# Expert logits with the gate weights stationary, and a reordered opening of a four-part transformer kernel on TensorE

## The edit

- The gate weights' high and low parts lie side by side in one tile, gws (64 columns). The logits are computed transposed: gws is stationary, and 512 tokens move. XThi goes against both parts, XTlo against the high part alone; rows 0 to 31 and 32 to 63 of the bank hold two sums. ACT copies them to SBUF, PE transposes them back behind two key tiles, and DVE adds the two.
- The small loads are issued by ACT's queue instead of SyncE's, with a semaphore of their own for cols; the order of the gates and the tails changes. The Exp table is loaded at the start, and Tanh comes later.
- The statistics of batch 0 come behind the first maximum on DVE.
- ACT makes the high parts of the first two expert weights before key block 1, POOL their low parts behind the last xln. The squares of the first tile's keys have four buffers; two come before the combine weights, two behind, and all four sums on DVE behind them.
- The second transposition of the hidden state comes after key tile 5, not 7. The wait for all key copies stands behind the combine transposes.
- PE multiplies a tile of zeros (bfloat16, 512 columns) nine times at the start.

```diff
@@ -112,8 +112,9 @@
         nmax = place("nmax", [P, TILES])
         rsum = place("rsum", [P, TILES])
         gwraw = place("gwraw", [P, KT, EXPERTS])
-        gwhi = place("gwhi", [P, KT, EXPERTS], F32R)
-        gwlo = place("gwlo", [P, KT, EXPERTS], F32R)
+        gws = place("gws", [P, KT, 2 * EXPERTS], F32R)
+        gwhi, gwlo = gws[:, :, 0:EXPERTS], gws[:, :, EXPERTS:2 * EXPERTS]
+        zeros = place("zeros", [P, 512], BF16)
         R = top[0]
         q0 = place("q0", [P, TOK], at=phat)
@@ -144,6 +145,7 @@
         combT = place("combT", [EXPERTS, TOK], at=o + 4608)
         left = place("left", [P, TILES, EXPERTS], at=o + 8704)
         combR = place("combR", [P, TILES, GROUP, 32], at=o + 9728)
+        lgT = place("lgT", [2 * EXPERTS, TOK], at=o + 9728)
         CE = place("CE", [P, GROUPS, TOK], at=phat)
         whi = [place(f"whi{t}", [P, MW], F32R, at=R + 3072 * t) for t in range(PARTS)]
@@ -153,6 +155,7 @@
         hidhi = [place(f"hidhi{h}", [P, HALF], F32R, at=R + 26624 + 2048 * h) for h in range(2)]
         hidlo = [place(f"hidlo{h}", [P, HALF], F32R, at=R + 30720 + 2048 * h) for h in range(2)]
         ksq = place("ksq", [P, 4 * HD], at=lnat)
+        ksq0 = [place(f"ksq0{c}", [P, 4 * HD], at=lnat + 2048 * c) for c in range(4)]
         wraw = [place(f"wraw{t}", [P, MW], at=R + 37888 + 3072 * t) for t in range(PARTS)]
         wv = place("wv", [P, HEADS, CDIM], at=R + 47104)
...
@@ -325,10 +328,6 @@
             sp.dma_start(w0[:], w0_d).then_inc(ld_w0, 16)
             for h in range(2):
                 sp.dma_start(ctxT[:, tile_cols(h, HALF)], ctxT_d[:, tile_cols(h, HALF)]).then_inc(ld_ctxT[h], 16)
-            sp.dma_start(cols[:, 0:TAIL], cols_d).then_inc(ld_small, 16)
-            sp.dma_start(cols[0:FFR, TAIL:NCOLS], tailg_d).then_inc(ld_small, 16)
-            sp.dma_start(cols[FFR:2 * FFR, TAIL:NCOLS], tailu_d).then_inc(ld_small, 16)
-            sp.dma_start(gates[:], gates_d.partition_broadcast(P)).then_inc(ld_small, 16)
             for h in range(2):
                 c = slice(h * HTILES, (h + 1) * HTILES)
                 sp.dma_start(x[:, c, :], x_d.rearrange("(t p) d -> p t d", p=P)[:, c, :]).then_inc(ld_x[h], 16)
@@ -419,6 +418,7 @@
             nc.gpsimd.memset(ident[:], 0.0).then_inc(pool_own, 1)
             nc.gpsimd.memset(mhalf[:], -0.5).then_inc(const, 1)
             nc.gpsimd.memset(ones[:], 1.0).then_inc(const, 1)
+            nc.gpsimd.memset(zeros[:].bitcast(F32), 0.0).then_inc(const, 1)
             pool.wait_ge(pool_own, 1)
             nc.gpsimd.affine_select(out=ident[:], in_=ident[:], compare_op=ALU.not_equal, fill=1.0, base=0,
                                     pattern=[[-1, P]], channel_multiplier=1).then_inc(const, 1)
@@ -479,15 +479,23 @@
                     if not (last and t > 0):
                         split_low(it + 2, (t + 2) % PARTS)
+            def first_squares(c):
+                pool.wait_ge(keys_out_ok, 8 * c + 1)
+                kv = kraw[:, 0, c * 512:(c + 1) * 512]
+                nc.gpsimd.tensor_tensor(ksq0[c][:], kv, kv, ALU.mult).then_inc(k_squared, 1)
+            pool.wait_ge(ln_out, 16)
+            for t in range(2):
+                split_low(t, t)
             pool.wait_ge(xt_tr, 4)
-            for c in range(4):
-                if c == 2:
-                    for t in range(2):
-                        split_low(t, t)
-                pool.wait_ge(keys_out_ok, 8 * c + 1)
-                key_squares(0, c, first=c == 0)
-                if c:
-                    key_scale(0, c - 1)
+            for c in range(2):
+                first_squares(c)
+            pool.wait_ge(comb_ok, 1)
+            for c in range(2, 4):
+                first_squares(c)
+            for c in range(3):
+                pool.wait_ge(k_sum_eps, c + 1)
+                key_scale(0, c)
             with pool.Fori(0, GROUPS - 1) as m:
                 moe_pool(m)
             moe_pool(GROUPS - 1, last=True)
@@ -574,15 +582,20 @@
         @block.scalar
         def _(s):
             act_ = nc.scalar.activation
+            s.dma_start(cols[:, 0:TAIL], cols_d).then_inc(ld_cols, 16)
+            s.dma_start(gates[:], gates_d.partition_broadcast(P)).then_inc(ld_small, 16)
+            s.dma_start(cols[0:FFR, TAIL:NCOLS], tailg_d).then_inc(ld_small, 16)
+            s.dma_start(cols[FFR:2 * FFR, TAIL:NCOLS], tailu_d).then_inc(ld_small, 16)
+            s.wait_ge(const, 2)
+            act_(table_out[:], ones[:], ACT.Exp).then_inc(exp_early, 1)
             for h in range(2):
                 s.wait_ge(ld_ctxT[h], 16)
             act_(ctxThi[:], ctxT[:], ACT.Copy).then_inc(ctx_wk_hi, 1)
-            s.wait_ge(ld_small, 64)
+            s.wait_ge(ld_cols, 16)
             for h in range(2):
                 s.wait_ge(proj, 2 * h + 1)
                 act_(q0[:, tile_cols(h, HALF)], bank[h][:], ACT.Identity, bias=cols[:, BQ:BQ + 1]).then_inc(q0_out, 1)
-            act_(tg[:], gates[:], ACT.Tanh).then_inc(tanh_ok, 1)
             def key_weights_high(ck):
                 s.wait_ge(ld_k[ck // 2], 16)
...
@@ -617,11 +632,6 @@
                     s.wait_ge(xt_tr, 2 * k + kt + 1)
                     act_(XThi[:, kt, tile_cols(half, HALF)], bank[banks[kt]][:], ACT.Copy).then_inc(xt_hi, 1)
-            keys_out(1, range(4), 4)
-            xt_high(0, (0, 1), 0)
-            keys_out(1, range(4, TILES), 4)
-            xt_high(1, (2, 3), 1)
             def split_first(t):
                 s.wait_ge(w_ld[t], 16)
                 act_(whi[t][:], wraw[t][:], ACT.Copy).then_inc(w_hi, 1)
@@ -629,9 +639,18 @@
             s.wait_ge(ctx_wk_lo, 5)
             for t in range(2):
                 split_first(t)
+            keys_out(1, range(4), 4)
+            xt_high(0, (0, 1), 0)
+            keys_out(1, range(4, 6), 4)
+            xt_high(1, (2, 3), 1)
+            keys_out(1, range(6, TILES), 4)
+            for h in range(2):
+                s.wait_ge(logits, h + 1)
+                act_(lgT[:, tile_cols(h, HALF)], bank[h][0:2 * EXPERTS, :], ACT.Copy).then_inc(lgT_out, 1)
+            keys_out(2, range(3), 4)
             s.wait_ge(lg_sub, 1)
             act_(lg[:], lg[:], ACT.Exp).then_inc(lg_exp, 1)
-            keys_out(2, range(TILES), 4)
+            keys_out(2, range(3, TILES), 4)
             act_(table_out[:], ones[:], ACT.Silu).then_inc(silu_early, 1)
             keys_out(3, range(TILES), 4)
             for h in range(2):
@@ -827,30 +846,31 @@
                     c = tile_cols(half, HALF)
                     V.tensor_tensor(XTlo[:, kt, c], bank[banks[kt]][:], f32(XThi[:, kt, c]), ALU.subtract).then_inc(xt_lo, 1)
-            def key_sums(m, c):
+            def key_sums(m, c, squares=ksq):
+                if squares is not ksq and c:
+                    v.wait_ge(k_sum_eps, c)
                 v.wait_ge(k_squared, m * 4 + c + 1)
-                V.tensor_reduce(kst[:], ksq[:].rearrange("p (h d) -> p h d", d=HD), AX.X, ALU.add).then_inc(k_summed, 1)
+                V.tensor_reduce(kst[:], squares[:].rearrange("p (h d) -> p h d", d=HD), AX.X, ALU.add).then_inc(k_summed, 1)
                 v.wait_ge(k_summed, m * 4 + c + 1)
                 V.tensor_scalar(kss[:, bass.ds(m, 1), c * 4:(c + 1) * 4].rearrange("p a b -> p (a b)"), kst[:],
                                 HD * EPS, None, ALU.add).then_inc(k_sum_eps, 1)
-            v.wait_ge(ld_small, 64)
+            v.wait_ge(ld_cols, 16)
             step(V.scalar_tensor_tensor(out=gain[:], in0=cols[:, GQ:GQ + 1], scalar=float(HD) ** 0.5,
                                         in1=cols[:, GK:GK + 1], op0=ALU.mult, op1=ALU.mult))
             for h in range(2):
                 v.wait_ge(proj, 2 * h + 2)
                 V.tensor_scalar(k0[:, tile_cols(h, HALF)], bank[2 + h][:], cols[:, BK:BK + 1], None, ALU.add).then_inc(k0_out, 1)
-            v.wait_ge(ld_x[0], 16)
-            v.wait_ge(ld_x[1], 16)
-            ln_stats(0)
             for b in range(BATCH):
                 v.wait_ge(energy, b + 1)
                 V.tensor_reduce(nmax[:, 2 * b:2 * b + 2], bank[4 + b][:].rearrange("p (i m) -> p i m", i=2), AX.X, ALU.max,
                                 negate=True).then_inc(a_max, 1)
-                if b:
-                    ln_stats(2 * b)
+                if b == 0:
+                    v.wait_ge(ld_x[0], 16)
+                    v.wait_ge(ld_x[1], 16)
+                ln_stats(2 * b)
             def normalise(b):
@@ -878,24 +898,23 @@
                 if b == BATCH - 2:
                     add_mix(0)
             v.wait_ge(ld_gw, 16)
-            step(V.tensor_copy(gwhi[:], gwraw[:]))
-            settle()
-            V.tensor_tensor(gwlo[:], gwraw[:], f32(gwhi[:]), ALU.subtract).then_inc(gate_split, 1)
+            step(V.tensor_copy(gwhi, gwraw[:]))
+            settle()
+            V.tensor_tensor(gwlo, gwraw[:], f32(gwhi), ALU.subtract).then_inc(gate_split, 1)
             for b in range(1, BATCH):
                 add_mix(b)
                 ln_apply(4 + b - 1, 2 * b - 2)
```

(55 more changed lines are left out.)

## What the kernel has to compute

```python
x = x + tanh(g_xattn[0]) * mix(layernorm(x), ctx)          # softmax(q k^T) over 256 tokens, mixes x
h = layernorm(x)
logits = h @ gate_weight.T                                 # 1024 tokens x 32 experts
probs = softmax(logits)
top_vals, top_idx = top_k(probs, 8)
...                                                        # keep until the cumulated share is 0.8, renormalise
combine = sum(one_hot(top_idx, 32) * rw[..., None])        # 1024 x 32
for e in range(32):
    g, u = split(h @ gate_up[e].T)
    out += (silu(g) * u) @ down[e].T * combine[:, e]
x = x + tanh(g_ffn[0]) * out
x = x + tanh(g_xattn[1]) * cross_attention(layernorm(x), ctx)   # 16 heads, keys from ctx @ Wk, rms-normed
x = x + tanh(g_ffn[1]) * ffn(layernorm(x))
```

## The kernel as it stood

| what | before |
|---|---|
| median time of 3 runs | 581.56 us (580.98 to 582.7) |
| the profiled execution, its own time | 583.1 us |
| its span | 581.3 us |
| PE busy | 559.1 us (96%) |
| DVE busy | 441.6 us (76%) |
| ACT busy | 317.4 us (55%) |
| POOL busy | 313.4 us (54%) |
| chain that ended last, share of PE | 90% |
| mean granted TensorE clock | 0.987 |

### One profiled run, no edit

How to read it: one execution, slowest core, us unless ns; L and a number is a source line. 1 busy time by engine, 2 the same in 40 slices (tenths; PEclk the granted TensorE clock), 3 DMA queues, 4 the chain that set the end, 5 groups by cost and what they waited for, 6 DMA issues and landing times.

```text
span 581.3 us, 9520 instructions
## 1 busy us (share of the span) xinstructions
PE 559.1 (96%) x3108; PEld 476.8 (82%) x3108; DVE 441.6 (76%) x897; ACT 317.4 (55%) x694; POOL 313.4 (54%) x306
## 2 busy tenths in 40 slices
PE   6999999999999999997799999999999999989996
PEld 4788788888888888875699999989999988877885
DVE  2877487878888788748788788878899999846543
ACT  3865533333334333335677777767777777753432
POOL 3434365756657566304566666756677788621000
PEclk9997999999999999999899999999999999999998
DMA  7700331221212210000012222211111111110001
GB/s 225 302 2 0 78 114 66 80 72 45 90 65 79 68 49 27 0 10 19 30 60 81 79 78 82 81 55 57 55 55 55 52 50 45 38 43 12 1 14 59
DMA packets 24867, 35.99 MB, mean 62 GB/s; under 512 B 3101, under 2 KB 20061, under 8 KB 24573
## 3 DMA queue, kind: packets, MB, share of 16 engines
q1 hardware_dynamic: 24828, 35.51, 18.7%
HBM read 25.93 MB, written 1.18 MB: 47 GB/s over the span
## 4 chain that ended last, share of the span: by engine, by line
PE 90%; ACT 3%; DVE 3%; DMA 1%; issue 1%; SPq 1%; POOL 1%; DVEq 0%; ACTq 0%
PE bank L275 26%; PE bank L276 25%; PE bank L277 25%; PE bank L1378 5%; PE bank L1352 2%; PE bank L1335 2%; DMA x<-in_x 1%; PE bank L1308 1%; PE bank L1204 1%; PE bank L1314 1%; ACT kraw L596 1%; PE bank L1230 1%; ACT A L604 1%; POOL ctxlo L512 0%; DVE qlo L1026 0%
## 5 line engine op out<-in xcount | busy, mean ns | idle before, releaser
L651 ACT ACTIVATE hidhi<-hid 128x512 fp32r<-128x512 f32 x48 | 30.3, 632 | 117.9 <-DVE hid L955 107.3
L713 ACT ACTIVATE Pm<-bank,nbias,qsc 128x256 f32<-128x256 f32 x128 | 72.2, 580 | 40.1 <-DVE nbias L1040 40.1
L525 POOL TENSOR_TENSOR Pm<-Pm,prec 128x512 f32<-128x512 f32 x64 | 66.6, 1041 | 46.0 <-DVE nbias L1040 27.9
L458 POOL TENSOR_TENSOR wlo<-wraw,whi 128x768 fp32r<-128x768 f32 x24 | 44.1, 1839 | 71.0 <-ACT whi L657 71.0
L951 DVE TENSOR_TENSOR act<-act,CE 128x512 f32<-128x512 f32 x48 | 65.7, 1368 | 17.7 <-ACT act L645 17.7
L275 PE MATMUL bank<-XThi,wlo 128*128 128x512 f32 x192 | 74.8, 389 | 0.0
L277 PE MATMUL bank<-XTlo,whi 128*128 128x512 f32 x192 | 74.7, 389 | 0.0
L276 PE MATMUL bank<-XThi,whi 128*128 128x512 f32 x192 | 74.7, 389 | 0.0
L470 POOL TENSOR_TENSOR ksq<-kraw 128x512 f32 (+1 forms) x32 | 44.2, 1380 | 14.3 <-DVE kss L835 9.5
L1036 DVE TENSOR_REDUCE smax<-bank 128x2 f32<-128x512 f32 x64 | 43.8, 685 | 8.9 <-PE bank L277 8.7
L517 POOL TENSOR_TENSOR qsc<-qss,mhalf 128x4 f32<-128x4 f32 x32 | 33.6, 1050 | 29.8 <-DVE qss L1032 29.5
(11 more groups left out here) (187 smaller groups left out, 1646.2 us busy)
## 6 DMA issues: line engine op xcount, KB each, us to landing
wraw<-in_moe SPq DMA_DIRECT2D x24, 384.0 KB, 3.0
wqraw<-in_wq SPq DMA_DIRECT2D x32, 128.0 KB, 2.3
phhi<-PHhi SPq DMA_DIRECT2D x32, 128.0 KB, 2.0
phlo<-PHlo SPq DMA_DIRECT2D x32, 128.0 KB, 2.1
CE<-combine SPq DMA_DIRECT2D x7, 512.0 KB
wo<-in_wo SPq DMA_DIRECT2D x1, 2048.0 KB, 13.7
wff<-in_wff SPq DMA_DIRECT2D x10, 192.0 KB, 2.8
x<-in_x SPq DMA_DIRECT2D x2, 512.0 KB, 5.7
```

The source lines that it names most:

```text
L458: nc.gpsimd.tensor_tensor(wlo[t][:], wraw[t][:], f32(whi[t][:]), ALU.subtract).then_inc(w_lo, 1)
L525: nc.gpsimd.tensor_tensor(pm, pm, prec[par][:, b, :].unsqueeze(2).broadcast_to([P, 2, SEQ]), ALU.mult).then_inc(s_norm, 1)
L713: act_(Pm[par][:, b, i, :], bank[4 + b][:, tile_cols(i, SEQ)], ACT.Exp, bias=nbias[:, b, i:i + 1], scale=qsc[par][:, 2 * b + i:2 * b + i + ...
```

## A guess before measuring

TensorE was taken to bound the stretch from the first key tiles to the experts. From 581.6 us, 5.7 for that stretch and 1.7 for the opening came off, giving 574.2 us; range 571.0 to 577.5 us.

## Timing with the edit

Change in run time: -1.3%.

The kernel after the change takes 574.4 us (median of 4 runs, 573.55 to 574.91), against 582.1 us for the kernel before (median of 4 runs, 580.98 to 582.7): a ratio of 0.9869, with a 95% interval of 0.9853 to 0.9884, 7.7 us less.

A forecast was written before the change was run, and what follows sets the result against it.

The forecast's parts named there:

- TensorE bounds this stretch, and time taken off reaches the end: First key tiles to experts: TensorE busy almost without a gap, so time taken off it there should reach the end.
- Logits and transposes back: 4.0 us less: Logits on TensorE: 6.7 us of narrow matmuls become 8 wide ones (1.9) plus 8 transposes (0.87), 4.0 us less.
- The key matmuls behind at full clock: 1.9 us: Behind the logits: if the clock stays up, nine key matmuls taking twice as long give back about 1.9 us.
- No wait for the last key copy: 0.5 to 0.7 us: Combine transposes, starting at 60.38 us, no longer wait for the last key copy: another 0.5 to 0.7 us.
- The routing on DVE then holds TensorE for a little, stretch gain 5.7 us: Before combine transposes: TensorE there at about 54.0 us, routing ends near 55.0; a little waiting, stretch gain 5.7 us.
- Opening: 1.7 us, by zeros on TensorE, an earlier issue of x and statistics behind the first maximum: Opening: zeros raise the clock earlier, x issues 2.4 us sooner, statistics free the first maximum; 1.7 us taken, not 3.
- The four key sums fit behind the first products: After the routing: the four key sums fit behind the first gate and up products; no separate size given.
- Slower by a clock that falls in the wait for the routing: TensorE idles for routing, clock falls, some 20 us of experts at half speed: about 10 us back, 584 us; chance 0.03.

## Looking back

### Why the prediction was right

The prediction said 574.2 us; 574.4 us was measured, against 582.1 us before. Main cause: the logits. As 48 matmuls with 32 moving columns they kept TensorE for 6.71 us and pulled its granted clock to 0.50, at which the key matmuls behind them ran. As 8 matmuls with 512 columns they take 1.86 us and the clock stays at 1.00. With the narrow form put back alone, the time from the first mixed x to the first expert product rose from 30.57 to 36.41 us, 5.84 us, and the kernel took 578.88 us; with the new form alone put into the kernel before, it took 577.34 against 581.39 us.

- *TensorE bounds this stretch, and time taken off reaches the end.* Right. 7.55 us were gained up to the first expert product, and the spans differ by 8.2. With wide matmuls of zeros added ahead of the logits, 4.72 us longer in this stretch, the kernel took 578.99 us.
- *Logits and transposes back: 4.0 us less.* Right, 4.21: 6.71 less 1.86 and 0.64. I had put all of it down to columns. Part of it is the clock: the pitch of the narrow matmuls doubled from 0.11 to 0.21 us before they ended, 6.7 us where 48 times 0.11 would be 5.3. So the fall cost about 1.4 us among the logits already.
- *The key matmuls behind at full clock: 1.9 us.* Right: 13.12 us for 48 became 12.10 less the 0.64 of the transposes between, 1.66 us. With wide matmuls of zeros filling the same time as the narrow logits the clock stayed at 1.00, while TensorE was equally busy by the profile's count; so it is the narrow matmuls that lose it, not the stretch's length. That stretch was 1.12 us shorter than with narrow logits, but the medians were the same (578.99 and 578.88 us), so these runs don't show that the gain by the clock reaches the end.
- *No wait for the last key copy: 0.5 to 0.7 us.* Right, 0.68 us.
- *The routing on DVE then holds TensorE for a little, stretch gain 5.7 us.* Wrong: the stretch gained 6.59 us, and TensorE never waited; the weights were ready 0.49 us before it came to them. I carried the routing over at its old length plus 0.5 us. Without the added step it became 0.95 us shorter, because the change also moves POOL's splits and squares out of its way: two DVE operations went from 0.70 and 1.09 us to 0.42 each, and the long ones had ended 0.27 and 0.28 us behind a POOL instruction beside them. With POOL kept busy during the routing, four operations took 0.88 to 1.15 us, the combine weights came late and the kernel took 577.66 us. The subtraction that took 0.70 us before kept 0.42 there, so when POOL delays an operation is only partly known.
- *Opening: 1.7 us, by zeros on TensorE, an earlier issue of x and statistics behind the first maximum.* Mis-sized: 0.96 us, and 1.4 us in three other executions with the same opening. The zeros did what I counted on (projections 6.00 to 4.22 us; without the zeros the first mixed x comes 2.0 us later and the kernel takes 575.81 us). What I had too large is the landing of x: issued 2.4 us sooner it landed only 0.5 to 0.7 us sooner (12.00 to 12.19 us against 12.69). In two of these, and with the small loads put back on SyncE (24.13 us), x held the opening, which ended 11.5 to 11.6 us behind its landing; before, it ended 12.5 us behind it. In the profiled execution of the kernel after, the projections held it instead: the second half of ctxT landed at 5.63 us in place of 4.6, so they started 1.16 us later. With the small loads put back they started at 4.75 us; whether x or the small loads on ACT's queue delay ctxT was not isolated.
- *The four key sums fit behind the first products.* Right: the first product of combine weights and activation starts on DVE at 56.94 us, directly behind the last sum, and TensorE shows no gap in its first 20 us of expert products.
- *Slower by a clock that falls in the wait for the routing.* It didn't happen, as there was no wait. Where TensorE did wait for the routing, idle for 2.46 us in one piece (POOL kept busy), the clock stayed at 1.00; a longer wait was not tried.

The two misses, 0.9 us too little for the stretch and 0.7 too much for the opening (0.3 by the other executions), offset each other, so the total is better than its terms, and that is luck. Another 0.65 us of the difference of spans comes from after the first expert product. Between 256 and 290 us the granted clock is 0.95 in the profiled executions of both kernels and 0.90 to 1.00 in those of the other runs. In the two with 1.00 the part behind the first expert product took 516.9 and 517.3 us, in the six others 518.0 to 518.95, so this moves a single time by about a microsecond; how much of the 7.7 us it holds was not isolated.

The Trainium skill, "TensorE: Matmul & The Clock Gate", in Part 1 on the clock gate, names two levels, 1.2 and 2.4 GHz, with the lower one as the default and the state after idling. The two levels agree with the pitches here (0.43 and 0.23 us for 512 columns). But the clock also fell where the profile shows no gap between matmuls, PE being busy for 5.00 us of 5.00 with narrow ones at a pitch of 0.11 us, and there the measurement decides. The profile's busy time doesn't tell how full the array is, so this doesn't say that full work loses the clock.

The Trainium skill, "GPSIMD Engine Reference", section 1, Specifications, says that the engine shares SBUF interfaces with VectorE, with contention for operations in a two-port mode or with two SBUF inputs. The traces agree in part: beside a busy POOL a product of two SBUF tiles went from 0.42 to 1.04 us, while the top-8 search stayed at 0.85. A one-input arithmetic step went from 0.17 to 0.88 us, which agrees only if it ran in such a mode, and the trace doesn't show that; a subtraction with two SBUF inputs kept its 0.42 us.

### What to carry to other kernels

Put the small matrix stationary and let the tokens move: here 48 matmuls of 32 columns cost three and a half times the 8 wide ones (6.71 us against 1.86, and 0.64 for the transposes back), and they took the clock down for the work behind them as well. When TensorE's time in a stretch is cut, time the chain that runs beside it as it will be, not as it was: here it got shorter because POOL's work had moved away, and it became the limit when POOL was kept busy. A load that is issued sooner need not land as much sooner (0.5 to 0.7 us for 2.4 here), and the load behind which the first matmul waits came 1 us later with the new order of issue; look at both landings after moving an issue.

### What the runs showed of the hardware

- A TensorE that the profile shows busy without a gap can still lose its clock: with matmuls of 32 columns before it, the granted clock fell to 0.50, and the first nine or ten wide matmuls behind them had a pitch of 0.43 us in place of 0.23. Whether their few columns or the new stationary tile for each does it was not separated. In the kernel with POOL kept busy, TensorE was idle for 2.46 us while it waited for the routing, and the clock stayed at 1.00.
- A 32-column matmul against a fresh 128x128 stationary tile has a pitch of 0.11 us, half the 0.23 us of one with 512 columns.
- Small DVE operations beside a POOL multiplication of 128x512 (1.13 us from one to the next) took up to about its length: 0.88 us in place of 0.17 for 8 elements a partition. A copy and an addition with a PSUM operand kept their 0.42 us, and so did one subtraction of SBUF tiles. In three cases where a single POOL instruction can be told, the DVE operation ended 0.27 to 0.28 us behind it.
- Nine bfloat16 matmuls of zeros from 1.31 us on cut the projections from 6.08 to 4.22 us: in the run without them all but the last passes had a pitch of 0.85 us, with them 0.43 from the third on. Only the pitch shows this: the granted clock reads 1.00 for the first 10 us with and without them.
